# Attention chains spread over the next pair's products, and the first experts' preparation spread over the attention

## The diff under test

The preparation of expert tile 0 moves into the attention's second and third pair, and that of tile 1 into the fourth. `invert` is split into `root` and `finish`, which can be called apart. Eight `up`s instead of six are issued ahead of the expert loop. At the start, the router's product and a fill of three products on weights stand behind the first `k_of`, `k_of(0, 1)` stands ahead of `turn(0, 1)`, and `turn_x(0)` ahead of `turn(0, 2)`. Two column groups of the weights (`ident`, `router`) change their place in `W`, so the first 512 columns of `W`, which a fill reads, no longer hold them. The rest of the diff only passes the new arguments.

```diff
...
-             ("ident", P), ("router", R * E), ("ones64", P), ("m_avg", C), ("pairs", P), ("heads", P), ("rank", E),
+             ("ones64", P), ("m_avg", C), ("pairs", P), ("heads", P), ("rank", E), ("ident", P), ("router", R * E),
...
-        FIRST, NORM = COLS["L0_bg"][0], COLS["ident"][0]
-        TURN = W[:, NORM:NORM + P + R * E]
+        FIRST, NORM, IDENT = COLS["L0_bg"][0], COLS["ones64"][0], COLS["ident"][0]
+        TURN = W[:, IDENT:IDENT + P + R * E]
...
-                    def invert(p):
+                    def root(p):
...
+                        assert chain.n == KINDS + 3, chain.n
+
+                    def finish(p):
+                        chain = Chain(dve, ln_newton, p * NEWTON + 2 + KINDS + 3)
...
-                        assert chain.n == NEWTON - 2, chain.n
+                        assert chain.n == NEWTON - 2 - KINDS - 3, chain.n
+
+                    def invert(p):
+                        root(p)
+                        finish(p)
...
                 k_of(0, 0)
+                center_router(pe, "L0", 7)
+                fill(6, 3)
                 turn(0, 0)
+                k_of(0, 1)
                 turn(0, 1)
-                center_router(pe, "L0", 7)
-                k_of(0, 1)
+                turn_x(0)
                 for q in range(Q - 1):
                     turn(q, 2)
-                    turn_x(q)
+                    if q:
+                        turn_x(q)
                     turn(q, 3)
+                    if q == 1:
+                        pe.wait_ge(a_xt.sem, a_xt.at(q + 1))
+                        ahead("on", 0)
                     k_of(q + 1, 0)
                     sums(q)
                     turn(q + 1, 0)
+                    if q == 1:
+                        pe.wait_ge(ln_taken.sem, ln_taken.at(1))
                     context(q)
                     turn(q + 1, 1)
                     outward(q)
+                    if q == 1:
+                        ahead("in", 0)
                     k_of(q + 1, 1)
+                    if q == 1:
+                        pe.wait_ge(ln_taken.sem, ln_taken.at(2))
                     joined(q)
+                    if q == Q - 2:
+                        pe.wait_ge(a_pt.sem, a_pt.at((q + 1) * NU + 2))
+                        ahead("back", 0)
                     apply(q)
                 q = Q - 1
+                pe.wait_ge(ln_normed.sem, ln_normed.at(1))
                 turn(q, 2)
                 turn_x(q)
-                pe.wait_ge(a_done.sem, a_done.at(2))
-                ahead("on", 0)
-                ahead("in", 0)
-                turn(q, 3)
-                sums(q)
-                context(q)
-                ahead("back", 0)
-                outward(q)
-                ahead("on", 1)
-                pe.wait_ge(ln_normed.sem, ln_normed.at(1))
-                joined(q)
-                ahead("in", 1)
                 pe.wait_ge(loaded_rest.sem, loaded_rest.at(16))
                 ahead("up", 0)
+                turn(q, 3)
+                ahead("up", 1)
+                pe.wait_ge(a_xt.sem, a_xt.at(q + 1))
+                ahead("on", 1)
+                sums(q)
+                pe.wait_ge(ln_taken.sem, ln_taken.at(3))
+                context(q)
+                outward(q)
+                ahead("in", 1)
+                ahead("turn", 0)
+                pe.wait_ge(ln_taken.sem, ln_taken.at(4))
+                joined(q)
+                pe.wait_ge(g_rows.sem, g_rows.at(1))
+                ahead("up", 2)
                 apply(q)
-                ahead("up", 1)
-                pe.wait_ge(ln_taken.sem, ln_taken.at(4))
-                ahead("up", 2)
-                ahead("up", 3)
+                for u in range(3, 8):
+                    ahead("up", u)
                 pe.wait_ge(a_done.sem, a_done.at(Q * 2))
-                ahead("turn", 0)
-                ahead("up", 4)
-                ahead("up", 5)
                 ahead("back", 1)
-                pe.wait_ge(g_rows.sem, g_rows.at(1))
                 ahead("on", 2)
 
             def scalar(act, ahead):
@@ -1407,6 +1431,10 @@
                             act.wait_ge(a_turned.sem, a_turned.at(n - 1))
                         if u == 0 and q > 1:
                             act.wait_ge(a_b1copy.sem, a_b1copy.at(q - 1))
+                        if (q, u) == (2, 2):
+                            ahead("square", 0)
+                        elif (q, u) == (Q - 1, 2):
+                            ahead("copy", 0)
                         b, r = divmod(u, R)
                         nc.scalar.activation(PC[:, u % 2, :], wide(2 * (u % 2)), ACT.Exp, bias=NM[:, u:u + 1],
                                              accum_out=SUM[:, q % 2, r * 2 + b:r * 2 + b + 1])\
@@ -1414,19 +1442,17 @@
                     act.wait_ge(a_xturned.sem, a_xturned.at(q + 1))
                     nc.scalar.copy(XT, wide(6).rearrange("p (j r c) -> p j r c", r=R, c=C)).then_inc(a_xt.sem, 1)
                 act.preload_act_table(ACT.Gelu)
-                ahead("square", 0)
-                ahead("copy", 0)
                 act.wait_ge(loaded_rest.sem, loaded_rest.at(16))
                 ahead("up", 0)
                 ahead("up", 1)
                 ahead("bend", 0)
+                ahead("rows", 0)
                 ahead("square", 1)
-                ahead("up", 2)
-                ahead("up", 3)
-                ahead("rows", 0)
-                ahead("up", 4)
-                ahead("up", 5)
+                for u in range(2, 6):
+                    ahead("up", u)
                 ahead("copy", 1)
+                ahead("up", 6)
+                ahead("up", 7)
 
             def vector(dve, ahead):
                 v = nc.vector
@@ -1448,24 +1474,27 @@
 
                 maximum(0, 0)
                 maximum(0, 1)
+                keep_router(dve, 7)
                 keep(0, 0)
+                maximum(0, 2)
                 keep(0, 1)
-                keep_router(dve, 7)
-                maximum(0, 2)
                 maximum(0, 3)
                 for q in range(Q):
                     keep(q, 2)
-                    if q == Q - 1:
+                    keep(q, 3)
+                    if q == 1:
                         ahead("front", 0)
-                        ahead("center", 0)
-                    keep(q, 3)
+                    elif q == Q - 1:
+                        ahead("front", 1)
                     maximum(q + 1, 0)
                     maximum(q + 1, 1)
                     dve.wait_ge(a_exp.sem, a_exp.at((q + 1) * NU))
                     v.reciprocal(SUM[:, q % 2, :], SUM[:, q % 2, :]).then_inc(a_inv.sem, 1)
-                    if q == Q - 1:
-                        ahead("invert", 0)
+                    if q == Q - 2:
+                        ahead("root", 0)
+                    elif q == Q - 1:
                         dve.wait_ge(loaded_rest.sem, loaded_rest.at(16))
+                        ahead("rank", 0)
                     dve.wait_ge(a_sums.sem, a_sums.at(q + 1))
                     v.tensor_copy(GT, PS[:, 6, 0:2 * P]).then_inc(a_gt.sem, 1)
                     keep(q + 1, 0)
@@ -1475,27 +1504,32 @@
                                         PS[:, 7 - r, 0:2 * P].rearrange("p (b d) -> p b d", b=2),
                                         w("heads").unsqueeze(1).to_broadcast([P, 2, P]), ALU.mult)\
                             .then_inc(a_ctxcopy.sem, 1)
+                    if q == Q - 1:
+                        ahead("weigh", 0)
                     keep(q + 1, 1)
                     dve.wait_ge(a_b1.sem, a_b1.at(q + 1))
                     dve.wait_ge(a_inv.sem, a_inv.at(q + 1))
                     v.tensor_tensor(B1S, PS[:, 6, 0:NU * C].rearrange("p (b c) -> p b c", b=NU),
                                     SUM[:, q % 2, :].unsqueeze(2).to_broadcast([P, NU, C]), ALU.mult)\
                         .then_inc(a_b1copy.sem, 1)
+                    if q == 1:
+                        ahead("center", 0)
+                    elif q == Q - 2:
+                        ahead("finish", 0)
+                    elif q == Q - 1:
+                        ahead("center", 1)
                     dve.wait_ge(a_mt.sem, a_mt.at(q + 1))
                     v.tensor_copy(MT, PS[:, 7, 0:C]).then_inc(a_mtcopy.sem, 1)
                     maximum(q + 1, 2)
                     maximum(q + 1, 3)
                     if q == Q - 1:
-                        ahead("rank", 0)
+                        ahead("root", 1)
                     for h in range(2):
                         dve.wait_ge(a_out.sem, a_out.at(q * 2 + (h + 1)))
                         xt = tile(X, q * 2 + h)
                         v.scalar_tensor_tensor(xt, PS[:, 6 + h, :], w("l0_bo"), xt, ALU.add, ALU.add)\
                             .then_inc(a_done.sem, 1)
-                ahead("front", 1)
-                ahead("center", 1)
-                ahead("weigh", 0)
-                ahead("invert", 1)
+                ahead("finish", 1)
                 ahead("front", 2)
 
```

(19 more changed lines are left out.)

## The computation

```python
def _L0_conv_ref(x, w_qkv, w_out, b_out):     # 8 heads of 32, S = 1024 positions per image
    q, k, v = split(einsum(w_qkv, x))
    k = softmax(k, axis=positions)
    context = einsum('bhdn,bhen->bhde', k, v)
    out = einsum('bhde,bhdn->bhen', context, q)
    return einsum(w_out, out) + b_out
...
x = x + _L0_conv_ref(_ln_c(x), ...)
t = _to_tokens(x)
t = t + _L0_ffn_ref(_ln_t(t), Wg, bg, W1, b1, W2, b2)   # 8 experts, 64 -> 256 -> 64, GELU, top 2 of 8
...
x = x + _L1_conv_ref(_ln_c(x), ...); t = t + _L1_ffn_ref(_ln_t(t), ...)
x = x + _L2_conv_ref(_ln_c(x), ...); t = t + _L2_ffn_ref(_ln_t(t), ...)
x = x + _L3_conv_ref(_ln_c(x), ...); t = t + _L3_ffn_ref(_ln_t(t), ...)
```

## Baseline

| | |
|---|---|
| median of 3 runs | 1672.18 us |
| the profiled execution, its own time | 1668.37 us |
| its span | 1666.5 us |
| TensorE busy in the span | 1554.1 us (93%) |
| VectorE busy | 940.8 us (56%) |
| ScalarE busy | 893.8 us (54%) |
| GpSimd busy | 509.8 us (31%) |
| mean granted TensorE clock | 0.981 |
| 15 to 40 us: TensorE busy, granted clock | 19.35 of 25 us, 0.93 |
| 40 to 60 us | 16.95 of 20 us, 0.91 |
| 60 to 80 us | 17.82 of 20 us, 1.00 |
| 80 to 100 us | 18.05 of 20 us, 1.00 |
| 100 to 120 us | 14.85 of 20 us, 1.00 |
| 120 to 140 us | 18.32 of 20 us, 0.92 |

### One profiled run, no edit

One profiled execution on the slowest core, in us unless ns is written; L12 is line 12 of the kernel. 1 busy time (PEld: TensorE's weight loads), 2 busy tenths in 40 slices (PEclk: granted clock), 3 DMA queues, 4 the chain that ended last, 5 costly groups with the idle time before them and its releaser, 6 DMA issues.

```text
span 1666.5 us, 41817 instructions
## 1 busy us (share of the span) xinstructions
PE 1554.1 (93%) x16780; PEld 684.9 (41%) x16780; DVE 940.8 (56%) x2223; ACT 893.8 (54%) x1262; POOL 509.8 (31%) x685
## 2 busy tenths in 40 slices
PE   6989999999999899989899988999999886999998
PEld 3543333334333333334577763333333422333332
DVE  4675545436775666540488877555452488454542
ACT  4335655555555554644577765555555600655554
POOL 0002322330000255600488862123323153232233
PEclk9999999999999999999899999999999898999999
DMA  6004233220000566348354430432422652223422
GB/s 277 26 2 102 52 88 67 52 51 39 13 1 29 131 153 147 89 162 295 125 159 154 146 129 20 86 68 53 95 59 52 51 52 51 53 58 83 90 58 71
DMA packets 99705, 145.44 MB, mean 87 GB/s; under 512 B 52024, under 2 KB 66488, under 8 KB 98448
## 3 DMA queue, kind: packets, MB, share of 16 engines
q1 hardware_dynamic: 99600, 144.13, 34.5%
HBM read 106.08 MB, written 25.44 MB: 79 GB/s over the span
## 4 chain that ended last, share of the span: by engine, by line
PE 43%; DVE 4%; issue 2%; POOL 1%; ACT 1%; DMA 1%; SPq 0%; DVEq 0%; POOLq 0%; ACTq 0%
PE PS L1039 14%; PE PS L1016 14%; PE PS L2235 4%; PE PS L2215 2%; PE PS L2513 1%; PE PS L2209 1%; PE PS L2228 1%; PE PS L981 1%; PE PS L2222 1%; PE PS L2529 1%; DVE ARENA L2638 1%; POOL ARENA L2675 1%; PE PS L398 1%; PE PS L989 1%; PE PS L408 1%
## 5 line engine op out<-in xcount | busy, mean ns | idle before, releaser
L1100 ACT ACTIVATE ARENA<-PS,W 128x1024 f32<-128x1024 f32 x384 | 408.6, 1110 | 313.5 <-PE PS L1039 215.3
L955 POOL TENSOR_TENSOR ARENA<-ARENA 128x512 f32<-128x512 f32 x168 | 213.2, 1269 | 671.7 <-DVE ARENA L1212 671.6
L1016 PE MATMUL PS<-ARENA,W 64*128 64x512 f32 x1536 | 360.3, 607 | 4.8 <-DVE ARENA L1131 2.4
L1039 PE MATMUL PS<-ARENA,W 128*64 128x512 f32 x1536 | 350.8, 599 | 2.6 <-DVE ARENA L1212 2.6
L1212 DVE SCALAR_TENSOR_TENSOR ARENA<-PS,W,ARENA 128x512 f32<-128x512 f32 x192 | 144.1, 751 | 322.6 <-PE PS L1039 291.1
L1016 PEld LDWEIGHTS PS<-ARENA,W 64*128 64x128 f32 x1536 | 140.5, 187 | 169.6 <-issue 103.8
L1039 PEld LDWEIGHTS PS<-ARENA,W 128*64 128x64 f32 x1536 | 101.8, 136 | 240.2 <-issue 232.0
L671 POOL TENSOR_TENSOR ARENA<-ARENA 128x512 f32<-128x512 f32 x56 | 73.7, 1316 | 249.8 <-DVE ARENA L803 247.3
L757 ACT ACTIVATE ARENA<-PS,W 128x1024 f32<-128x1024 f32 x64 | 67.9, 1109 | 46.2 <-PE PS L691 46.2
L2235 PE MATMUL PS<-ARENA 32*32 32x64 f32 x4224 | 77.5, 217 | 2.5 <-issue 2.5
L803 DVE SCALAR_TENSOR_TENSOR ARENA<-PS,W,ARENA 128x512 f32<-128x512 f32 x64 | 47.8, 751 | 52.7 <-PE PS L702 43.7
(11 more groups left out here) (245 smaller groups left out, 2255.7 us busy)
## 6 DMA issues: line engine op xcount, KB each, us to landing
ARENA<-scratch_g SPq DMA_DIRECT2D x48, 768.0 KB, 11.4
ARENA<-scratch_g SPq DMA_DIRECT2D x80, 256.0 KB, 5.4
ARENA<-scratch_g SPq DMA_DIRECT2D x16, 512.0 KB, 8.8
W<-w_dram SPq DMA_DIRECT2D x1, 7299.5 KB, 20.9
ARENA<-XN SPq DMA_DIRECT2D x12, 512.0 KB, 3.1
ARENA<-XN SPq DMA_DIRECT2D x24, 256.0 KB, 7.7
scratch_x<-ARENA SPq DMA_DIRECT2D x8, 512.0 KB, 4.6
scratch_b<-ARENA SPq DMA_DIRECT2D x8, 512.0 KB, 3.7
```

The source lines that it names most:

```text
L955: nc.gpsimd.tensor_tensor(SUM[:, k, :], SUM[:, k, :], TMP[:, e % 2, :], ALU.add)\
L1016: last = mm(PS[:, (u % UPS) * R + r, :], w(layer + "_w1", b * 128, (b + 1) * 128, half(r)), XS[half(r), t % 2, :], start=True, stop=True)
L1039: last = mm(PS[half(r), out_of(e), :], w(layer + "_w2", b * C, (b + 1) * C), H[:, u % HS, r * T:(r + 1) * T], start=part == 0, stop=part = ...
L1100: f(H[:, u % HS, :], PS[:, at:at + R, :].rearrange("p a b -> p (a b)"), ACT.Gelu, bias=w(layer + "_b1", b, b + 1)).then_inc(e_gelu.sem, 1)
```

## On the chip

The edit hardly moved the run time (-0.35%).

| | before | after |
|---|---|---|
| median of 11 runs | 1670.66 us (1666.77 to 1673.89) | 1664.35 us (1660.03 to 1667.90) |
| ratio, with its 95% interval | | 0.9965 (0.9954 to 0.9977) |
| span of the profiled execution | 1666.5 us | 1665.0 us |
| TensorE, VectorE, ScalarE busy | 1554.1, 940.8, 893.8 us | 1554.7, 940.1, 893.5 us |
| granted clock, 15 to 40, 40 to 60 us | 0.93, 0.91 | 1.00, 1.00 |

What follows compares the result with a forecast made beforehand. The prediction took TensorE, 93% busy, to bound the kernel. Its terms summed as 4.5 + 5.2 + 0.6 - 2.5 = 7.8 us gained, from 1672.2 to about 1664.5 us, with a range of 1660.0 to 1669.0 us.

Steps and rivals of the forecast that it cites:

- The start's gain: Start of the attention: the second pair's key product starts at about 41.7 us instead of 46.24, 4.5 us gained.
- the loss in the middle: Second and third pair: inserted work makes the second slip about 1.3 us and the third about 1.2, together 2.5 us lost.
- the two gains at the end: Fourth pair's third transposes to the first down, 5.2 us gained; the gates' DMA starting earlier, perhaps 0.6 us.
- the end stretch: Fourth pair's third transposes to the first down: about 25.3 us instead of 30.5, so 5.2 us gained.
- The gates' DMA: Where TensorE lost 1.5 us: the gates' DMA starts earlier, worth perhaps 0.6 us.
- The rival: Third and fourth pair: inserted chains delay maximum and exponential some 4 us each, TensorE's clock falls, time about 1674 us.

## Review

### Why the total was right and a step of it wrong

**The main cause is the start of the attention, not the spread preparation.** With the start's change alone the kernel took 0.9964 (0.9951 to 0.9977) of the time before, which is all that the full change brings (0.9965, 0.9954 to 0.9977). With the spread preparation alone it took 1.0000 (0.9987 to 1.0013). The spread preparation takes about as much in the middle pairs as it gives back at the end, or 1 us more: in the traces the first `down` came 0.96 us later with it alone, and 0.92 us later with both changes than with the start's alone. The predicted time of 1664.5 us came within 0.2 us of the measured 1664.35, and that closeness is luck: the kernel before came out 1.5 us lower in this comparison (1670.66 us) than in the three runs that the forecast started from, and the gain was 6.3 us between the medians instead of 7.8. The start's gain was put a little too low, the loss in the middle a little too low, and the two gains at the end too high:

| term | predicted | measured, counted from the first key product |
|---|---|---|
| start, up to the second pair's key product | -4.5 us | -4.86 us (18.70 to 13.84) |
| second and third pair | +2.5 us | +2.91 us (51.77 to 54.68) |
| fourth pair's third transposes to the first down | -5.2 us | -3.19 us (30.55 to 27.36) |
| from there to the norm behind the experts (forecast: the gates' earlier DMA) | -0.6 us | +0.24 us |
| sum | -7.8 us | -4.90 us at the norm behind the experts |

The measured ratio means a gain of 5.8 us (3.8 to 7.7), and the 4.90 of the trace lies inside that.

- **The start was read rightly.** TensorE waited 2.56 us for the first exponential, and then ran its transposes at half the speed, 1.94 us for a group of 1.09. The fill took that wait, and the second key product was drawn forward, so that VectorE's next maximum began earlier and TensorE's next wait for an exponential fell from 2.57 to 0.67 us.
- **The cost in the middle pairs was read rightly.** The forecast was that the two turning products and the turn back delay TensorE, and that the second half of the Newton chain outlasts VectorE's wait. The two turning products took TensorE's time (0.76 and 0.71 us), and TensorE waited 1.00 us for the chain, then took 0.63 for the turn back. The second pair slipped 1.65 us and the third 1.25, against 1.3 and 1.2 forecast. With the spread preparation alone the middle pairs lost 2.94 us too.
- **The step that failed is the end stretch**, from the fourth pair's third transposes to the first `down`, forecast as 21.4 us of work and some 4 us of gaps, 25.3 us in all, a gain of 5.2. It took 27.36, a gain of 3.19. The gaps were there, 1.63, 0.85 and 0.96 us behind VectorE's rank chain and the copies after it, but what they do to the clock was left out: it fell to its lower level (a mean of 0.83 between 100 and 120 us), and three groups behind them cost 2.94 us more (`apply` 3.68 instead of 1.93, an `up` 2.08 instead of 1.13, `joined` 0.69 instead of 0.45). With three fill products in the first two of those waits the three groups took their full-speed times and the stretch 24.66 us. The clock was counted where the profile of before showed it low, and not where the change made new waits.
- **The gates' DMA brought nothing.** It was to give back 0.6 us of the 1.5 that TensorE waits behind the first `down` (0.92 and 0.55 us). Its copies start at 113.70 us instead of 125.27, and the wait of 0.55 is gone, but the first scaling is now held by VectorE, which has the rank chain of the next tile to finish first. TensorE waits 1.78 us for that scaling.
- **The rival didn't come about.** It was that the inserted chains delay the third and fourth pair by their whole length, some 4 us each, and that the time is about 1674 us. The chains put 5.7 us of work on VectorE in the second and third pair (0.97, 0.97, 1.27 and 2.49 us), but these were only 2.91 us longer, with TensorE's added products in that; and the granted clock there stayed at 1.00.

What stays open: the intervals of the whole times are some 2 us wide to either side, so they don't tell whether the spread preparation costs a microsecond, as the traces have it, or nothing. Each kernel has one profile, and the low clock at 120 us of the kernel before was absent with the start's change alone. Whether it comes in every execution isn't shown, and so not whether the end stretch is 3.19 us shorter (27.36 against 30.55) or 2.00 (against the 29.36 of the start's change alone).

### What to carry to other kernels

Where TensorE is busy 90% of the time, a short wait can cost twice: its length, and the lower clock behind it. Products on any data at hand gave back 2.64 us in one wait of 2.24 us; in two waits of 1.63 and 0.85 us they won 2.70, of which the clock behind the next wait took 1.70 again, so look for the next wait before counting the gain. When work is spread into stages that are nearly full, price what it adds there (2.9 us here) against what it takes from the end (2.0 to 3.2 us), and try each half of such a change alone.

### What the runs showed of the hardware

- No single long wait is needed for the clock to fall. In the fourth pair of the kernel after, waits of 1.63, 0.85 and 0.96 us within six microseconds brought it down, with `apply` at 3.68 instead of 1.93 us; with the first two of them filled it stayed up there. With the spread preparation alone it fell already behind 1.62 and 0.85 us (`outward` 1.97 instead of 1.10). With the start's change alone one wait of 2.40 us in the same stretch did not: its next eight `up` products took 1.99 us, and in the kernel before, behind the same wait, 3.00. The Trainium skill ("TensorE: Matmul & The Clock Gate", Part 1) names two clock levels for TensorE, 1.2 and 2.4 GHz; durations of 3.68 and 1.93 us for the same products agree. The rows behind the wait of 2.40 us, of the kernel before and of the start's change alone:

```profile
119.07 3.00 PE L1016 MATMUL PS<-ARENA,W 64*128 64x512 f32 x8 [2.40 <-DVE ARENA L1131]
```

```profile
114.14 1.99 PE L1016 MATMUL PS<-ARENA,W 64*128 64x512 f32 x8 [2.40 <-DVE ARENA L1131]
```

- The start of the kernel differs from profile to profile. The first six centring products took 4.53 us before and 5.46 after, with the same instructions (the same six take 2.84 us at a later norm), and the first key product stood between 27.48 and 28.67 us in the six profiles. That is a fifth of what was to be measured here.
- A fill can move a low stretch instead of removing it: with the fourth pair filled, the clock fell one wait later (5.40 instead of 3.70 us for the same products), 1.02 of the 2.70 us won were left at the norm behind the experts, and the whole time stayed at 0.9963 (0.9950 to 0.9976) of before.
